# Products of embedded fields on VectorE: repeated fields read from SBUF instead of from a PSUM copy

## Chip, cores and metric

One core of a Trainium2 chip runs the whole program. The metric is the time of one execution on the device in microseconds. The profile is taken from one such execution; its span runs from the first recorded instruction to the last.

## The reference

A recommendation tower: 32 embedding tables are gathered for 1024 rows, two layers of a compressed interaction network are formed from the products of all pairs of fields, and a three-layer network ends in one number per row.

```
e = stack([tbl_f[ids[:, f]] for f in range(32)], axis=1)      # (1024, 32, 32)
# layer 1: cur0 = relu(einsum over pairs of fields, filter_0)
z   = einsum('bhd,bmd->bhmd', x0, prev)                       # prev = x0, then cur0
cur = relu(einsum('bpd,pn->bnd', z.reshape(b, h*m, d), W[0])) # 128 maps
# layer 2: the same with prev = cur0 and filter_1
z = sum over d of concat(cur0, cur1)                          # (1024, 256)
h = concat([z, dense_ctx]); h = relu(h @ W_top1 + b_top1); h = relu(h @ W_top2 + b_top2)
y = h @ W_top3                                                # all in fp32
```

## The kernel before

The batch is cut into 8 tiles of 128 rows and the width of 32 into steps of 4, which makes 64 groups. A group has 512 columns (4 values of d times 128 rows). All engines run the same group loop, and a group's second layer runs beside the first layer of the group after it.

**Layer 2 of a group G** has 8 steps. In each step TensorE makes four fills (`fill`, three matmuls each, L911 to L913): two into banks for ScalarE, two into banks for VectorE. ScalarE scales its two banks by the fields (L597, eight activations of 128 columns) into the tile `scaled`; VectorE scales and adds its two (L767, eight operations) into another part of `scaled`. ScalarE has two banks only, so the next step's fills wait for its scaling (`fill_scaled`). GpSimd folds `scaled` together: a transfer that adds upper parts onto lower ones (`add_by_transfer`, L392), `add_chain` (L400), `fold_levels` (two adds on L411, a wide and a narrow one, then L417), and `pool_group` (L425 to L433). ScalarE's scaling of the group behind writes where the folds have read, and waits for them (`folded`, `transferred`): steps 2 and 6 wait for the wide add of L411, steps 3 and 7 for L417.

**Layer 1 of group G + 1** lies between these steps. The fields of group G + 2 are transposed, stored to DRAM and loaded again by SyncE (`spread_group`): first `repeated`, each field repeated four times down the partitions, then the five blocks of `pairs` with fields shifted by a distance. ScalarE's `copy_repeated` (L550) copies half of `repeated` (256 columns) into the PSUM bank `spread`, after its scaling of steps 0 and 2. VectorE's `make_pairs` (L728), after its own steps 0 and 2, multiplies the half of all five blocks in place: in0 is `pairs` in SBUF, in1 the copied half in `spread`, read once for each block. ScalarE then rounds the products (`round_pairs`, L559, one activation a half, and `take_last`, L567) after its step 3, and VectorE subtracts to get the rests (`take_rests`, L734, in0 `pairs`, in1 `rounded`, both in SBUF) after its step 3. TensorE contracts the rounded products after its step 4 (`contract_rounded`, L850 and L851) and the rests after step 5 (L854, L832). ScalarE and VectorE split the sum into a high and a low part (L543, L740) for the fills of the next group.

**GpSimd's order in a group** is: transfer of duo 0 (L392), two gathers (L384), a wait for VectorE's rests (`rests_ready`), fold of the duo before (L411, L411, L417), L400, L425 to L433; then transfer of duo 1, fold of duo 0, two gathers, L400. In every eighth group `fold_pooled` adds two adds (L439, L442) between the fold and the gathers. The gathers end with group 51, since 48 of the 256 are issued ahead of the loop and each group issues four.

Of the kernel before, what the change touches and what calls it, by code (L numbers as in the profile page):

```python
# [28 lines left out]
P = 128  # L29
# [6 lines left out]
BLOCKS = 5  # L36
# [25 lines left out]

ROUNDED = 0
FULL_AFTER, HIGH_AFTER, RESTS_AFTER, LAST_CONTRACT_AFTER = 4, 4, 5, 6
REPEAT_AFTER = [0, 2]
LAST_COPIES, ROUND_AFTER, REST_AFTER = 3, 3, 3

FILTER_REST, PAIR_REST = 1, 2
HALF = COLS // 2
# [8 lines left out]
def positive(count):  # L78

    return not isinstance(count, int) or count > 0  # L80
# [12 lines left out]
def loads(G, par):  # L93

    return G // 2 + par


def dlrm_tower(nc, dense, ids, tables, w_top1, b_top1, w_top2, b_top2, w_top3, filter0, filter1, out):
    fp32, fp32r, int32 = mybir.dt.float32, mybir.dt.float32r, mybir.dt.int32
    ALU, ACT, AX = mybir.AluOpType, mybir.ActivationFunctionType, mybir.AxisListType  # L100

    with ExitStack() as ctx:
        def sb(name, shape, dt=fp32):
            return ctx.enter_context(nc.sbuf_tensor(name, shape, dt))

        def pb(name, dt=fp32):
            return ctx.enter_context(nc.psum_tensor(name, [P, COLS], dt))

        def sem(name):
            return ctx.enter_context(nc.semaphore(name))  # L110
# [17 lines left out]
        repeated = sb("repeated", [P, 2, COLS])  # L128
# [48 lines left out]
        s_banks, v_banks = inner[0:S_RING], inner[S_RING:RING]  # L177
        maps_sum = pb("maps_sum")


        spread = pb("spread")
        repeated_half = spread[:, 0:HALF]
        turned_fields = maps_sum[:, 0:P]
        turned = [spread, maps_sum]

# [23 lines left out]
        turned_stored = sem("turned_stored")  # L209
        repeated_loaded = [sem(f"repeated_loaded{par}") for par in range(2)]  # L210
        moved_loaded = [[sem(f"moved_loaded{par}_{t}") for t in range(BLOCKS)] for par in range(2)]
        repeated_copied = sem("repeated_copied")
        pairs_ready = sem("pairs_ready")
        last_high_ready = sem("last_high_ready")
        masks_ready = sem("masks_ready")
# [265 lines left out]
        def _(act):  # L481
# [32 lines left out]
            def fields_can_be_taken(G):  # L514
                act.wait_ge(rows_gathered, (G // GROUPS_OF_BT + 1) * (16 * FIELDS))
                if positive(G - 1):

                    act.wait_ge(chain_added, (G - 1) * (DUOS * V_ADDS))
                    act.wait_ge(fill_scaled, (G - 1) * (TILES * S_FILLS))

            def take_fields(G, par):
                nc.scalar.activation(fields[:, par, :, :], rows_of(G), ACT.Copy).then_inc(fields_ready, 1)

            def early_can_be_taken(G):
                act.wait_ge(rows_gathered, (G // GROUPS_OF_BT + 1) * (16 * FIELDS))
                if positive(G - 1):
                    act.wait_ge(fields_turned, G - 1)

            def take_early(G):
                nc.scalar.activation(early[:, :, :], embedded[:, :, bass.ds(G * TILES, TILES)],  # L530
                                     ACT.Copy).then_inc(early_ready, 1)
# [11 lines left out]
                nc.scalar.activation(maps_high[:, par, :], maps_sum[:, :],  # L543
                                     ACT.Relu).then_inc(maps_high_ready, 1)

            def copy_repeated(G, par, half):

                act.wait_ge(repeated_loaded[par], loads(G, par) * 16)
                act.wait_ge(pairs_ready, (G - 1) * 2 + BLOCKS + half)
                nc.scalar.activation(repeated_half, repeated[:, par, half * HALF:(half + 1) * HALF],  # L550
                                     ACT.Copy).then_inc(repeated_copied, 1)

            def round_pairs(G, par, half):

                act.wait_ge(pairs_ready, (G - 1) * 2 + BLOCKS + half + 1)
                if half == 0:
                    act.wait_ge(block_contracted, G * BLOCKS)
                cols = slice(half * HALF, (half + 1) * HALF)
                nc.scalar.activation(rounded[:, 0:FULL - ROUNDED, cols], pairs[:, par, ROUNDED:FULL, cols],  # L559
                                     ACT.Copy).then_inc(pairs_rounded, 1)  # L560
# [19 lines left out]
            def group(G, par, more1, more2):  # L580
                for step in range(STEPS):
                    duo, i = step // S_FILLS, step % S_FILLS
                    if i == 0 and positive(G):
                        act.wait_ge(transferred[duo], G * 16)
                    if i in FOLDED_FOR and positive(G):

                        act.wait_ge(folded, G * (DUOS * FOLDS) + (FOLDED_FOR[i] + (duo - DUOS) * FOLDS))
                    if more1 and step == FIELDS_AFTER:
                        fields_can_be_taken(G + 1)
                    if more2 and step == EARLY_AFTER:  # L590
                        early_can_be_taken(G + 2)
                    for a in range(2):
                        j = duo * 2 + a
                        act.wait_ge(inner_ready, G * SLOTS + (step * 4 + a + 1))
                        for c in range(UNIT_H):
                            at = (REGIONS[i] * UNIT_H + c) * MAPS
                            last = nc.scalar.activation(scaled[:, duo, a, at:at + MAPS],  # L597
                                                        s_banks[a][:, c * MAPS:(c + 1) * MAPS], ACT.Copy,
                                                        scale=fields[:, par, j, i * UNIT_H + c:i * UNIT_H + c + 1])
                        last.then_inc(fill_scaled, 1)  # L600
                    for half in range(2):
                        if more1 and step == REPEAT_AFTER[half]:
                            copy_repeated(G + 1, 1 - par, half)
                    if more2 and step == EARLY_AFTER:
                        take_early(G + 2)
                    if more2 and step == TURNED_AFTER:
                        take_turned(G + 2)
                    if more1 and step == FIELDS_AFTER:
                        take_fields(G + 1, 1 - par)
                    if more1 and step == ROUND_AFTER:  # L610
                        round_pairs(G + 1, 1 - par, 0)
                        round_pairs(G + 1, 1 - par, 1)
                        take_last(G + 1, 1 - par)
                    if not more1 and step == HALF_COPY_AFTER:
                        copy_half(0)
                    if more1 and step == MAPS_AFTER:
                        take_maps(G + 1, 1 - par)
# [45 lines left out]
        def _(dve):  # L663
# [56 lines left out]
            def make_pairs(G, par, half):  # L720

                if half == 0:
                    for t in range(BLOCKS):
                        dve.wait_ge(moved_loaded[par][t], loads(G, par) * 16)
                dve.wait_ge(repeated_copied, (G - 1) * 2 + half + 1)
                blocks = pairs[:, par, :, half * HALF:(half + 1) * HALF]
                again = repeated_half.rearrange("p (o c) -> p o c", o=1).to_broadcast((P, BLOCKS, HALF))
                nc.vector.tensor_tensor(blocks, blocks, again, ALU.mult).then_inc(pairs_ready, 1)  # L728

            def take_rests(G, par, first):  # L730
# [304 lines left out]
```

## Time and profile before

| | us |
|---|---|
| median of 2 runs | 1715.85 (1715.74 to 1715.95) |
| profiled execution | 1715.73, span 1713.9 |
| TensorE busy | 1676.1 (98%) |
| TensorE's weight loads busy | 1332.9 (78%) |
| VectorE busy | 1539.8 (90%) |
| ScalarE busy | 1413.8 (82%) |
| GpSimd busy | 1413.5 (82%) |

The granted clock of TensorE is at full speed in all forty slices of the page. A row of the groups gives line, engine, operation, output and inputs with their shapes, the count, the busy time and the mean of one, and behind the bar the idle time of the engine just ahead of them with what ended it. A row in order of time gives start and duration in us, merged where neighbours have one line ("x8"), and in brackets the idle time before it. L384 and L392 on GpSimd are the times in which it writes the transfers' descriptors.

### The profile page before, as it was taken

The numbers are of one execution on the slowest core, as the hardware profiler recorded it, in microseconds if no ns is written. First come the engines' busy times: TensorE is split into PE (matmuls) and PEld (weight loads), VectorE is DVE, ScalarE is ACT, GpSimd is POOL, SyncE is SP. The second block draws the span as 40 slices with busy tenths as digits, with TensorE's granted clock in tenths as the row PEclk, the third lists the DMA queues.
The fourth block names the chain that finished last, engine by engine and source line by source line (L and its number), as shares of the span: only waits on it lengthen the run. The fifth ranks groups of instructions, "written<-read, shape, count | busy, mean of one in ns | idle before, by whom it ended". The sixth has DMA issues, their size and how long they took to land.

```text
span 1713.9 us, 35333 instructions
## 1 busy us (share of the span) xinstructions
PE 1676.1 (98%) x7163; PEld 1332.9 (78%) x7163; DVE 1539.8 (90%) x4457; ACT 1413.8 (82%) x4710; POOL 1413.5 (82%) x1174
## 2 busy tenths in 40 slices
PE   2999999999999999999999999999999999999999
PEld 1788888888888888888888888888888888888884
DVE  3899999999999999999999999999999999999983
ACT  2788888888888888888888888888888888888883
POOL 7688888988998898898898898898898876566565
PEclk9999999999999999999999999999999999999999
DMA  4565666666566566566566566666656656656631
GB/s 104 128 151 128 144 150 136 138 147 143 132 146 150 127 147 154 124 148 158 120 149 153 127 147 147 136 138 147 141 133 146 148 128 147 149 119 151 153 68 20
DMA packets 121831, 232.36 MB, mean 136 GB/s; under 512 B 17784, under 2 KB 39608, under 8 KB 121801
## 3 DMA queue, kind: packets, MB, share of 16 engines
q0 software_dynamic: 42736, 120.74, 38.7%
q1 hardware_dynamic: 78242, 110.57, 20.0%
q10 hardware_dynamic: 823, 0.75, 0.1%
q14 instruction: 24, 0.20, 0.0%
q8 instruction: 6, 0.10, 0.0%
HBM read 107.22 MB, written 8.26 MB: 67 GB/s over the span
## 4 chain that ended last, share of the span: by engine, by line
PE 95%; POOL 3%; issue 1%; DVE 0%; ACT 0%; DMA 0%; POOLq 0%; DVEq 0%
PE inner L911 27%; PE inner L913 27%; PE inner L912 27%; PE maps_sum L854 3%; PE maps_sum L851 3%; PE maps_sum L850 3%; POOL embedded L384 1%; PE maps_sum L832 1%; POOL scaled L411 1%; PE inner L892 1%; PE inner L983 0%; PE maps_sum L821 0%; POOL scaled L400 0%; POOL total L425 0%; POOL total L417 0%
## 5 line engine op out<-in xcount | busy, mean ns | idle before, releaser
L597 ACT ACTIVATE scaled<-inner,fields 128x128 f32<-128x128 f32 x4096 | 1114.9, 385 | 232.6 <-PE inner L913 207.1
L767 DVE SCALAR_TENSOR_TENSOR scaled<-inner,fields,scaled 128x128 f32<-128x128 f32 x4096 | 1105.3, 345 | 116.7 <-PE inner L913 86.2
L911 PE MATMUL inner<-filter_high,maps_low 128*128 128x512 f32 x2048 | 814.0, 397 | 1.0 <-DVE maps_low L740 1.0
L913 PE MATMUL inner<-filter_high,maps_high 128*128 128x512 f32 x2048 | 808.4, 395 | 0.0
L912 PE MATMUL inner<-filter_low,maps_high 128*128 128x512 f32 x2048 | 807.5, 394 | 0.0
L411 POOL TENSOR_TENSOR scaled<-scaled 128x1024 f32<-128x1024 f32 (+1 forms) x256 | 507.8, 1984 | 55.3 <-DVE rests L734 45.2
L911 PEld LDWEIGHTS inner<-filter_high,maps_low 128*128 128x128 f32 x2048 | 385.4, 188 | 101.1 <-issue 9.8
L913 PEld LDWEIGHTS inner<-filter_high,maps_high 128*128 128x128 f32 x2048 | 385.2, 188 | 90.5
L912 PEld LDWEIGHTS inner<-filter_low,maps_high 128*128 128x128 f32 x2048 | 386.1, 189 | 86.1
L384 POOL DMA_INDIRECT embedded<-in_tbl,ids_all x256 | 371.3, 1450 | 72.9 <-issue 67.6
L392 POOL DMA_DIRECT2D scaled<-scaled x127 | 166.3, 1309 | 128.1 <-ACT scaled L597 125.1
L728 DVE TENSOR_TENSOR pairs<-pairs,spread 128x1280 f32<-128x1280 f32 x126 | 186.9, 1483 | 0.0
L734 DVE TENSOR_TENSOR rests<-pairs,rounded 128x2560 fp32r<-128x2560 f32 (+1 forms) x64 | 178.3, 2786 | 0.8 <-ACT rounded L567 0.8
L559 ACT ACTIVATE rounded<-pairs 128x1024 fp32r<-128x1024 f32 x126 | 129.9, 1092 | 0.0
L417 POOL TENSOR_TENSOR total<-scaled 128x256 f32<-128x256 f32 x128 | 94.5, 738 | 10.0
L400 POOL TENSOR_TENSOR scaled<-scaled 128x256 f32<-128x256 f32 x128 | 99.9, 780 | 0.2
L851 PE MATMUL maps_sum<-rounded,filter_high 128*128 128x512 f32 x252 | 99.0, 393 | 0.0
L850 PE MATMUL maps_sum<-rounded,filter_low 128*128 128x512 f32 x252 | 99.0, 393 | 0.0
L425 POOL TENSOR_SCALAR total<-total 128x512 f32<-128x512 f32 x64 | 95.6, 1494 | 0.1
L854 PE MATMUL maps_sum<-rests,filter_high 128*128 128x512 f32 x252 | 68.9, 395 | 0.0
L854 PEld LDWEIGHTS maps_sum<-rests,filter_high 128*128 128x128 f32 x252 | 47.3, 188 | 11.4
L850 PEld LDWEIGHTS maps_sum<-rounded,filter_low 128*128 128x128 f32 x252 | 47.3, 188 | 11.1
(88 smaller groups left out, 659.9 us busy)
## 6 DMA issues: line engine op xcount, KB each, us to landing
scaled<-scaled POOLq DMA_DIRECT2D x127, 896.0 KB, 7.4
pairs<-wrapped_fields SPq DMA_DIRECT2D x313, 256.0 KB, 8.3
repeated<-wrapped_fields SPq DMA_DIRECT2D x63, 256.0 KB
wrapped_fields<-early_t SPq DMA_DIRECT2D x126, 64.0 KB
embedded<-in_tbl,ids_all POOLq DMA_INDIRECT x256
top<-in_W_top SPq DMA_DIRECT2D x2, 256.0 KB, 7.9
top<-in_W_top SPq DMA_DIRECT2D x1, 512.0 KB, 6.0
pairs<-wrapped_fields ACTq DMA_DIRECT2D x2, 256.0 KB, 5.0
```

The lines of the kernel that those rows point to most:

```text
L384: pool.indirect_dma_start(embedded[:, f, bt * WIDTH:(bt + 1) * WIDTH], None, tables[f][:, :], bass.IndirectOffsetOnAxis(ap=ids_all[:, bt, ...
L392: pool.dma_start(tiles[:, :, MAPS:UPPER], tiles[:, :, UPPER + MAPS:2 * UPPER], accum_op=ALU.add).then_inc(transferred[n % DUOS], 16)
L411: nc.gpsimd.tensor_tensor(tiles[:, :, 0:width], tiles[:, :, 0:width], tiles[:, :, width:2 * width], ALU.add).then_inc(folded, 1)
L597: last = nc.scalar.activation(scaled[:, duo, a, at:at + MAPS], s_banks[a][:, c * MAPS:(c + 1) * MAPS], ACT.Copy, scale=fields[:, par, j, i ...
L728: nc.vector.tensor_tensor(blocks, blocks, again, ALU.mult).then_inc(pairs_ready, 1)
L734: nc.vector.tensor_tensor(rests[:, first - ROUNDED:, :], pairs[:, par, first:, :], rounded[:, first - ROUNDED:, :].bitcast(fp32), ALU.subt ...
L767: nc.vector.scalar_tensor_tensor(out=acc, in0=v_banks[step % 2 * 2 + a][:, c * MAPS:(c + 1) * MAPS], scalar=fields[:, par, duo * 2 + a, h: ...
L850: nc.tensor.matmul(maps_sum[:, :], filter0_low[:, at, :], rounded[:, at, :], start=(t == 0), stop=False)
L854: nc.tensor.matmul(maps_sum[:, :], filter0_high[:, at, :], rests[:, at, :], start=False, stop=False).then_inc(block_contracted, 1)
L911: nc.tensor.matmul(y[:, :], low, filter1_high[:, cols], start=True, stop=False)
L912: nc.tensor.matmul(y[:, :], high, filter1_low[:, cols], start=False, stop=False)
L913: nc.tensor.matmul(y[:, :], high, filter1_high[:, cols], start=False, stop=True).then_inc(inner_ready, 1)
```

## The change

`copy_repeated`, its two places in ScalarE's group, its semaphore and the name `repeated_half` are removed. `make_pairs` reads the half straight from `repeated`, the SBUF tile that the load fills, and waits for that load (`repeated_loaded`) once a group, at half 0. The order of all other work stays.

```diff
--- before.py
+++ after.py
@@ -62,7 +62,6 @@
 
 ROUNDED = 0
 FULL_AFTER, HIGH_AFTER, RESTS_AFTER, LAST_CONTRACT_AFTER = 4, 4, 5, 6
-REPEAT_AFTER = [0, 2]
 LAST_COPIES, ROUND_AFTER, REST_AFTER = 3, 3, 3
 
 FILTER_REST, PAIR_REST = 1, 2
@@ -177,9 +176,7 @@
         s_banks, v_banks = inner[0:S_RING], inner[S_RING:RING]
         maps_sum = pb("maps_sum")
 
-
         spread = pb("spread")
-        repeated_half = spread[:, 0:HALF]
         turned_fields = maps_sum[:, 0:P]
         turned = [spread, maps_sum]
 
@@ -209,7 +206,6 @@
         turned_stored = sem("turned_stored")
         repeated_loaded = [sem(f"repeated_loaded{par}") for par in range(2)]
         moved_loaded = [[sem(f"moved_loaded{par}_{t}") for t in range(BLOCKS)] for par in range(2)]
-        repeated_copied = sem("repeated_copied")
         pairs_ready = sem("pairs_ready")
         last_high_ready = sem("last_high_ready")
         masks_ready = sem("masks_ready")
@@ -543,13 +539,6 @@
                 nc.scalar.activation(maps_high[:, par, :], maps_sum[:, :],
                                      ACT.Relu).then_inc(maps_high_ready, 1)
 
-            def copy_repeated(G, par, half):
-
-                act.wait_ge(repeated_loaded[par], loads(G, par) * 16)
-                act.wait_ge(pairs_ready, (G - 1) * 2 + BLOCKS + half)
-                nc.scalar.activation(repeated_half, repeated[:, par, half * HALF:(half + 1) * HALF],
-                                     ACT.Copy).then_inc(repeated_copied, 1)
-
             def round_pairs(G, par, half):
 
                 act.wait_ge(pairs_ready, (G - 1) * 2 + BLOCKS + half + 1)
@@ -598,9 +587,6 @@
                                                         s_banks[a][:, c * MAPS:(c + 1) * MAPS], ACT.Copy,
                                                         scale=fields[:, par, j, i * UNIT_H + c:i * UNIT_H + c + 1])
                         last.then_inc(fill_scaled, 1)
-                    for half in range(2):
-                        if more1 and step == REPEAT_AFTER[half]:
-                            copy_repeated(G + 1, 1 - par, half)
                     if more2 and step == EARLY_AFTER:
                         take_early(G + 2)
                     if more2 and step == TURNED_AFTER:
@@ -722,9 +708,9 @@
                 if half == 0:
                     for t in range(BLOCKS):
                         dve.wait_ge(moved_loaded[par][t], loads(G, par) * 16)
-                dve.wait_ge(repeated_copied, (G - 1) * 2 + half + 1)
+                    dve.wait_ge(repeated_loaded[par], loads(G, par) * 16)
                 blocks = pairs[:, par, :, half * HALF:(half + 1) * HALF]
-                again = repeated_half.rearrange("p (o c) -> p o c", o=1).to_broadcast((P, BLOCKS, HALF))
+                again = repeated[:, par, half * HALF:(half + 1) * HALF].rearrange("p (o c) -> p o c", o=1).to_broadcast((P, BLOCKS, HALF))
                 nc.vector.tensor_tensor(blocks, blocks, again, ALU.mult).then_inc(pairs_ready, 1)
 
             def take_rests(G, par, first):
```

## Rows read from the trace of the kernel before

**Rows 1.** The page: busy time of each engine, and the chain that ended last.
```profile
PE 1676.1 (98%) x7163; PEld 1332.9 (78%) x7163; DVE 1539.8 (90%) x4457; ACT 1413.8 (82%) x4710; POOL 1413.5 (82%) x1174
...
PE 95%; POOL 3%; issue 1%; DVE 0%; ACT 0%; DMA 0%; POOLq 0%; DVEq 0%
```

**Rows 2.** Waits of TensorE over the span: waiting line, releaser, us in total, times, longest.
```profile
PE maps_sum L883 <- POOL early_t L450: 31.8, 1, 31.8
...
PE inner L911 <- DVE maps_low L740: 1.0, 1, 1.0
```

**Rows 3.** Groups of instructions by line (busy us, mean ns, idle before), and L734's forms.
```profile
L597 ACT ACTIVATE scaled<-inner,fields 128x128 f32<-128x128 f32 x4096 | 1114.9, 385 | 232.6 <-PE inner L913 207.1
...
L728 DVE TENSOR_TENSOR pairs<-pairs,spread 128x1280 f32<-128x1280 f32 x126 | 186.9, 1483 | 0.0
...
L550 ACT ACTIVATE spread<-repeated 128x256 f32<-128x256 f32 x126 | 55.4, 439 | 0.0
...
L734 DVE TENSOR_TENSOR rests<-pairs,rounded x64: 693/2819/2824, 51.3 to 1645.4; 128x2560 fp32r<-128x2560 f32 x63, 128x512 fp32r<-128x512 f32 x1
```

**Rows 4.** VectorE in order of time: start, duration (us), line; the two products, L734.
```profile
796.90 1.49 DVE L728 TENSOR_TENSOR pairs<-pairs,spread 128x1280 f32<-128x1280 f32 x1
...
802.44 1.48 DVE L728 TENSOR_TENSOR pairs<-pairs,spread 128x1280 f32<-128x1280 f32 x1
...
805.90 2.82 DVE L734 TENSOR_TENSOR rests<-pairs,rounded 128x2560 fp32r<-128x2560 f32 x1
```

**Rows 5.** GpSimd in order of time, in the same group.
```profile
796.68 1.29 POOL L411 TENSOR_TENSOR scaled<-scaled 128x512 f32<-128x512 f32 x1
...
801.30 0.77 POOL L400 TENSOR_TENSOR scaled<-scaled 128x256 f32<-128x256 f32 x1
803.43 1.33 POOL L392 DMA_DIRECT2D scaled<-scaled  x1 [1.36 <-ACT scaled L597]
805.07 1.08 POOL L384 DMA_INDIRECT embedded<-in_tbl,ids_all  x1 [0.30 <-issue]
806.45 3.13 POOL L384 DMA_INDIRECT embedded<-in_tbl,ids_all  x1 [0.30 <-issue]
809.56 2.45 POOL L411 TENSOR_TENSOR scaled<-scaled 128x1024 f32<-128x1024 f32 x1
...
812.09 1.29 POOL L411 TENSOR_TENSOR scaled<-scaled 128x512 f32<-128x512 f32 x1
```

**Rows 6.** ScalarE and TensorE's weight loads in order of time, in the same group.
```profile
800.17 0.44 ACT L550 ACTIVATE spread<-repeated 128x256 f32<-128x256 f32 x1
...
802.97 2.06 ACT L559 ACTIVATE rounded<-pairs 128x1024 fp32r<-128x1024 f32 x2
...
805.53 2.17 ACT L597 ACTIVATE scaled<-inner,fields 128x128 f32<-128x128 f32 x8
...
812.12 2.18 ACT L597 ACTIVATE scaled<-inner,fields 128x128 f32<-128x128 f32 x8 [1.58 <-PE inner L913]
...
805.40 0.19 PEld L850 LDWEIGHTS maps_sum<-rounded,filter_low 128*128 128x128 f32 x1
...
807.93 0.19 PEld L911 LDWEIGHTS inner<-filter_high,maps_low 128*128 128x128 f32 x1
...
814.67 0.19 PEld L911 LDWEIGHTS inner<-filter_high,maps_low 128*128 128x128 f32 x1
```

**Rows 7.** L384 over the span (min/median/max ns), and one in the prologue.
```profile
L384 POOL DMA_INDIRECT embedded<-in_tbl,ids_all x256: 940/1076/3172, 2.9 to 1385.4; - x128
...
51.27 0.69 DVE L734 TENSOR_TENSOR rests<-pairs,rounded 128x512 fp32r<-128x512 f32 x1 [0.79 <-ACT rounded L567]
...
51.52 1.25 POOL L384 DMA_INDIRECT embedded<-in_tbl,ids_all  x1 [0.30 <-issue]
```

**Rows 8.** GpSimd in order of time, in a group without gathers.
```profile
1617.57 1.21 POOL L392 DMA_DIRECT2D scaled<-scaled  x1 [4.72 <-ACT scaled L597]
1622.95 2.40 POOL L411 TENSOR_TENSOR scaled<-scaled 128x1024 f32<-128x1024 f32 x1 [4.17 <-DVE rests L734]
```

## Prediction

> **What bounds the kernel now.** I read the page's busy times and its chain first: TensorE is busy 1676.1 of 1713.9 us, and the chain runs on it for 95% [rows 1]. Then TensorE's waits: the largest, 31.8 us, stands ahead of the loop, and the fills have one of 1.0 in the whole span [rows 2]. So nothing that ScalarE, VectorE or GpSimd does late reaches the end yet, and nothing that they do sooner can help. The change can only cost, and it costs where one of them becomes so late that TensorE stands. The question is therefore how much room each of TensorE's waits has. For that I read one group in the middle of the loop on each engine [rows 4 to 6].
>
> **What is removed.** 126 ScalarE copies of 439 ns, 55.4 us in all [rows 3]. ScalarE's scaling copies sat idle 232.6 us, 207.1 of it for TensorE's fills [rows 3]: the time taken off one queue goes into these waits. Worth 0 in the loop, at most one copy (0.4 us) before the first group. With the copies go 126 waits of VectorE for them; in their place comes one wait a group for the load. The load is issued ahead of the five loads of the shifted fields, which VectorE waits for anyway: 0.
>
> **What is changed.** 126 products had one input in SBUF and one in PSUM; now both come from SBUF. Their own length: L728 takes 1.483 us for 1280 elements. The nearest row with both inputs in SBUF is L734, 693 ns for 512 and 2819 ns for 2560 elements [rows 3]; that is 1.038 ns an element and 0.162 us fixed, so 1.49 us for 1280. Length alone: 0.01 us a product, 126 times, on an engine that isn't the bound: 0.
>
> **What the two SBUF inputs do to GpSimd.** This is where I put the cost. L734 is the one instruction of the loop with two SBUF inputs, so I looked at what GpSimd does beside it. A gather (L384) has a median of 1.08 us; the longest has 3.17 [rows 7]. In the group shown one starts at 806.45, inside L734 (805.90 to 808.72), and ends at 809.58, 0.86 us after it; the gather before it started at 805.07, ahead of L734, and took 1.08 [rows 4, 5]. In the prologue the short L734 (51.27 to 51.96) meets a gather at 51.52 that ends 0.81 us after it [rows 7]. So GpSimd work that reads SBUF is held until a VectorE instruction with two SBUF inputs is through, and a gather which has started first is not held. No row shows a GpSimd TENSOR_TENSOR in that place; it reads 128x1024 and more, so I take it to be held in the same way. The bounds: not held at all (0), or held for each whole product (1.49 us, twice a group).
>
> Now the group with the products in this role, each time read off a row and shifted:
> - Product half 0 runs 796.90 to 798.39 [rows 4]. GpSimd's fold (L411) started at 796.68 and needs 1.29 [rows 5]. If it is held while the product runs, it ends about 1.4 to 1.5 later, and all behind it shifts.
> - The next add (L400) stood at 801.30 for 0.77 [rows 5]; shifted it would start near 802.75, inside product half 1 (802.44 to 803.92 [rows 4]). It starts at 803.92 and ends at 804.69.
> - The transfer (L392) started at 803.43 after 1.36 of idle time [rows 5]; now it starts at 804.69, so 1.26 late. Its idle time no longer absorbs the delay.
> - The first gather moves from 805.07 to 806.33. It was ahead of L734's start (805.90); now it's caught, and ends at 808.72 + 0.86 = 809.58. The second follows with the 0.30 that lies between gathers and the median's 1.08 [rows 5, 7]: 810.96. The fold L411, which started at 809.56 [rows 5], starts 1.40 late.
> - ScalarE's scaling at 812.12 writes where the wide part of that fold has read; the fold's narrow part starts at 812.09 [rows 5, 6], so there is no room at all. It ends at 814.30 (812.12 + 2.18); 1.40 later that is 815.70. TensorE's weight load of the fill that overwrites its bank is at 814.67 [rows 6]: TensorE waits 1.0 us.
> - The next group starts 1.0 later for TensorE and 1.4 later for GpSimd. Its fold then begins 0.4 later against product half 0, so just behind it, is held again, and L400 again falls into half 1: the same 1.0 comes back in each group.
>
> Gathers stand in 52 groups (256 less the 48 ahead of the loop, four a group). The first has no fold beside its product: 51 groups. In the last twelve GpSimd idles 4.72 ahead of the transfer and 4.17 ahead of the fold [rows 8], more than two products: 0. The sum is at most 51 x 1.0 = 51 us. For the first six groups or so I take 0.3 each instead (second rival: VectorE's delay keeps GpSimd's pattern favourable until the adds of fold_pooled push it back): 6 x 0.3 + 45 x 1.0 = 47. The profiled execution took 1715.7 us on its own count (span 1713.9), the median is 1715.85: 1715.85 + 47 = 1763.
>
> The Trainium skill, "SBUF — State Buffer", section "Who interferes with whom", says that a VectorE instruction with two SBUF inputs contends with a GpSimd instruction that reads SBUF, and that whichever issues first has the shared port for its whole length while the other blocks. The first half agrees with the stretched gathers (3.13 beside 1.08 [rows 5]). The second half is seen only from one side: no row has such a VectorE instruction behind a GpSimd fold. By it the first product would wait for the fold's end; that is the second rival below.
>
> **The rivals.**
> - Nothing is held that matters (a fold is not stopped, or only bit by bit): all as before, 1715.5. For it: no row has a GpSimd add beside L734, and the gather is another kind of work. Against: the gathers' rows. It decides from a GpSimd delay below 0.83: then the first gather (805.07) still starts before 805.90 and nothing reaches the fold. This is the case that isn't slower. 0.20.
> - VectorE is the one that waits: product half 0 starts when the fold ends, 797.97 (796.68 + 1.29), 1.07 late. Half 1 then ends at 804.99. ScalarE's second rounding copy, which ended at 805.03 [rows 6], waits for it; the scaling behind it goes from 805.53 to 806.6 and ends at 808.8 instead of 807.70, and the weight load at 807.93 [rows 6] stands 1.0. But L400 now fits in front of half 1, the gathers slip in ahead of L734, and the fold is only 0.3 later; so GpSimd gains 0.7 on TensorE, the next product waits 0.4, and it settles at 0.3 a group: 51 x 0.3 = 15, 1731. For it: the fold starts 0.22 ahead of the product. Against: a push of 1 us to GpSimd, as the two extra adds of every eighth group, ends the pattern for good. 0.22, with 1722 to 1745.
> - GpSimd's delays (main case), 1745 to 1785: 0.50.
> - GpSimd becomes the bound itself: both products held in full, 2.97, less the 1.36 idle: 1.6 x 51 = 82, 1797. For it: a held transfer as well, of which there is no row. 0.06.
> - Faster by more than 2%: TensorE would have to be faster; only a shorter pitch of its matmuls could do it. 0.02.
>
> **How the numbers follow.** 2% (34 us) is about what a measurement of this kernel can tell from no change. Slower by over 2% (above 1750): nearly all of the main case, 0.47, the bound case 0.06, and a rest of 0.05 from the second rival's upper part: 0.58. Faster 0.02. Within: 0.40. The range reaches from the case without any effect (1714) to the upper end of the main case (1785); it leaves out the bound case and the tail. The main case's own range is 1745 to 1785.
>
> **What would show it.** In the profile after: the means of L384 and L411 above those of before; L728 at about 1.48 us if it is never held, with some of 2.5 if the fold goes first; a new row in TensorE's waits, "PE inner L911" on ScalarE's L597 of some 45 us and 50 times (in the second rival about 15, or on L850); PE's share of busy time down to about 95%; ScalarE's L597 idle for "POOL scaled L411" instead of for TensorE; GpSimd's idle time ahead of L392 mostly gone in the groups with gathers. Wrong would make it: L411 and L400 keeping their means beside the products, or a hold that ends early enough for the first gather to start ahead of L734.

## The result and the profile after

| | before | after |
|---|---|---|
| median of 2 runs, us | 1715.85 | 1780.10 (1780.03 to 1780.17) |
| ratio of the times | | 1.0375, 95% interval 1.0358 to 1.0391 |
| span of the profiled execution | 1713.9 | 1778.3 |
| TensorE busy | 1676.1 (98%) | 1707.2 (96%) |
| GpSimd busy | 1413.5 (82%) | 1555.8 (87%) |
| ScalarE busy | 1413.8 (82%) | 1368.6 (77%) |
| VectorE busy | 1539.8 (90%) | 1569.7 (88%) |

The change costs 64 us. Below, an instruction is "held" or "caught" when it has to stand until an instruction of the other engine is through; the profile shows this as a longer duration. ScalarE is 45 us less busy, as its copies are gone, and GpSimd is 142 us busier with the same 1174 instructions. The line numbers of the kernel after are 4 to 14 lower: the scaling L597 is L586, the folds L411 are L407, the adds L417 and L400 are L413 and L396, the transfer L392 is L388, the gather L384 is L380, the product L728 is L714, the rests L734 are L720, the fills L911 to L913 are L897 to L899.

The page of the kernel after, its busy times, its chain and its costliest groups:

```profile
PE 1707.2 (96%) x7163; PEld 1323.3 (74%) x7163; DVE 1569.7 (88%) x4457; ACT 1368.6 (77%) x4584; POOL 1555.8 (87%) x1174
...
PE 78%; POOL 13%; ACT 4%; issue 3%; DVE 1%; DMA 0%; POOLq 0%; ACTq 0%; DVEq 0%
...
L586 ACT ACTIVATE scaled<-inner,fields 128x128 f32<-128x128 f32 x4096 | 1117.4, 391 | 333.1 <-POOL scaled L407 166.6
...
L407 POOL TENSOR_TENSOR scaled<-scaled 128x1024 f32<-128x1024 f32 (+1 forms) x256 | 567.8, 2218 | 56.7 <-DVE rests L720 46.6
...
L380 POOL DMA_INDIRECT embedded<-in_tbl,ids_all x256 | 386.8, 1511 | 72.6 <-issue 67.2
...
L388 POOL DMA_DIRECT2D scaled<-scaled x127 | 166.4, 1310 | 49.0 <-ACT scaled L586 49.0
...
L714 DVE TENSOR_TENSOR pairs<-pairs,repeated 128x1280 f32<-128x1280 f32 x126 | 209.3, 1661 | 0.0
...
L396 POOL TENSOR_TENSOR scaled<-scaled 128x256 f32<-128x256 f32 x128 | 157.5, 1230 | 0.2
```

Against [rows 1] TensorE has lost 17 points of the chain, 10 of them to GpSimd. Against [rows 3] the product's mean is 1.66 instead of 1.48 us, and the scaling's largest idle time is for the fold (166.6 us) where it was for TensorE. L396's mean was 0.78 us, L407's 1.98. The transfer was idle 128.1 us ahead and now 49.0.

Waits of TensorE and of its weight loads over the span (waiting line, releaser, us in total, times, longest):

```profile
PE inner L897 <- ACT scaled L586: 29.5, 50, 0.7
...
PEld inner L897 <- ACT scaled L586: 88.9, 153, 1.1
```

In [rows 2] the fills had one wait of 1.0 us. The new one has the predicted pair of lines and the predicted count of 50 (29.5 us on the fills' matmuls, 88.9 on their weight loads, which wait first). The 29.5 us lie below the 45 that were forecast for this row; TensorE's busy time is also 31.1 us longer with the same 7163 matmuls. One group of the loop, of VectorE and GpSimd in order of time; it answers to [rows 4, 5]:

```profile
858.89 1.49 DVE L714 TENSOR_TENSOR pairs<-pairs,repeated 128x1280 f32<-128x1280 f32 x1
...
864.44 1.88 DVE L714 TENSOR_TENSOR pairs<-pairs,repeated 128x1280 f32<-128x1280 f32 x1
...
868.32 2.81 DVE L720 TENSOR_TENSOR rests<-pairs,rounded 128x2560 fp32r<-128x2560 f32 x1
...
885.61 1.49 DVE L714 TENSOR_TENSOR pairs<-pairs,repeated 128x1280 f32<-128x1280 f32 x1
...
859.03 2.51 POOL L407 TENSOR_TENSOR scaled<-scaled 128x512 f32<-128x512 f32 x1
...
864.86 2.06 POOL L396 TENSOR_TENSOR scaled<-scaled 128x256 f32<-128x256 f32 x1
...
866.87 1.33 POOL L388 DMA_DIRECT2D scaled<-scaled  x1
...
868.51 3.56 POOL L380 DMA_INDIRECT embedded<-in_tbl,ids_all  x1 [0.30 <-issue]
...
873.34 3.79 POOL L407 TENSOR_TENSOR scaled<-scaled 128x1024 f32<-128x1024 f32 x2
```

And of ScalarE and TensorE's weight loads, which answers to [rows 6]:

```profile
866.36 1.06 ACT L548 ACTIVATE rounded<-pairs 128x1024 fp32r<-128x1024 f32 x1 [0.28 <-DVE pairs L714]
...
875.88 2.18 ACT L586 ACTIVATE scaled<-inner,fields 128x128 f32<-128x128 f32 x8 [3.33 <-POOL scaled L407]
...
877.08 0.19 PEld L897 LDWEIGHTS inner<-filter_high,maps_low 128*128 128x128 f32 x1 [1.05 <-ACT scaled L586]
```

From one product half 0 to the next are 26.72 us (858.89 to 885.61). Half 0 holds the narrow fold: it starts at 859.03, needs 1.29, and ends at 861.54, 1.16 behind the product. Half 1 holds the add L396: 2.06 instead of 0.77. So the transfer has no idle time in front of it, the first gather (868.51) comes behind the start of the rests (868.32) and takes 3.56, the second follows, and the fold for which ScalarE's step 6 waits starts at 873.34, 2.2 us behind the rests' end at 871.13; before, 0.84 (809.56 - 808.72 [rows 4, 5]). ScalarE idles 3.33 for it and TensorE's weight load 1.05. One thing isn't in the working: half 1 itself takes 1.88 instead of 1.49, and the second rounding copy waits for it (0.28).

Over the loop, from one product half 0 to the next, a group takes 25.44 us on average in the kernel before. In the kernel after the first two still do, and from the third on 50 groups are longer: 43 take 26.7 to 26.8 (1.31 more), the six in which `fold_pooled` runs 26.3 (0.87 more, with half 1 at 1.48), and one 27.46 (2.0 more). Together that is 64 us. The groups without gathers take 25.4 again.

### The profile page after: what moved, and what is told of

It reads as the page before. It is cut to its first block, busy times and chain, and to the rows that moved or that the text cites. A ratio compares the mean times of both kernels' runs of the same rounds, so it can differ in the third digit from the quotient of the medians.

```text
span 1778.3 us, 35021 instructions
## 1 busy us (share of the span) xinstructions
PE 1707.2 (96%) x7163; PEld 1323.3 (74%) x7163; DVE 1569.7 (88%) x4457; ACT 1368.6 (77%) x4584; POOL 1555.8 (87%) x1174
## 4 chain that ended last, share of the span: by engine, by line
PE 78%; POOL 13%; ACT 4%; issue 3%; DVE 1%; DMA 0%; POOLq 0%; ACTq 0%; DVEq 0%
PE inner L897 23%; PE inner L899 22%; PE inner L898 22%; POOL scaled L407 4%; POOL embedded L380 4%; ACT scaled L586 4%; PE maps_sum L840 3%; PE maps_sum L836 3%; PE maps_sum L837 3%; POOL scaled L396 1%; POOL total L421 1%; POOL total L413 1%; POOL scaled L388 1%; DVE scaled L753 1%; PE inner L878 1%
## 5 line engine op out<-in xcount | busy, mean ns | idle before, releaser
L586 ACT ACTIVATE scaled<-inner,fields 128x128 f32<-128x128 f32 x4096 | 1117.4, 391 | 333.1 <-POOL scaled L407 166.6
L897 PE MATMUL inner<-filter_high,maps_low 128*128 128x512 f32 x2048 | 827.9, 404 | 34.0 <-ACT scaled L586 29.5
L899 PE MATMUL inner<-filter_high,maps_high 128*128 128x512 f32 x2048 | 808.8, 395 | 0.0
L407 POOL TENSOR_TENSOR scaled<-scaled 128x1024 f32<-128x1024 f32 (+1 forms) x256 | 567.8, 2218 | 56.7 <-DVE rests L720 46.6
L897 PEld LDWEIGHTS inner<-filter_high,maps_low 128*128 128x128 f32 x2048 | 385.1, 188 | 178.0 <-ACT scaled L586 88.9
L899 PEld LDWEIGHTS inner<-filter_high,maps_high 128*128 128x128 f32 x2048 | 385.2, 188 | 90.8
L380 POOL DMA_INDIRECT embedded<-in_tbl,ids_all x256 | 386.8, 1511 | 72.6 <-issue 67.2
L388 POOL DMA_DIRECT2D scaled<-scaled x127 | 166.4, 1310 | 49.0 <-ACT scaled L586 49.0
L714 DVE TENSOR_TENSOR pairs<-pairs,repeated 128x1280 f32<-128x1280 f32 x126 | 209.3, 1661 | 0.0
L720 DVE TENSOR_TENSOR rests<-pairs,rounded 128x2560 fp32r<-128x2560 f32 (+1 forms) x64 | 177.6, 2775 | 0.8 <-ACT rounded L556 0.8
L396 POOL TENSOR_TENSOR scaled<-scaled 128x256 f32<-128x256 f32 x128 | 157.5, 1230 | 0.2
L548 ACT ACTIVATE rounded<-pairs 128x1024 fp32r<-128x1024 f32 x126 | 136.0, 1087 | 14.2 <-DVE pairs L714 13.5
L413 POOL TENSOR_TENSOR total<-scaled 128x256 f32<-128x256 f32 x128 | 107.1, 836 | 10.0
L726 DVE SCALAR_TENSOR_TENSOR maps_low<-maps_sum,maps_high 128x512 fp32r<-128x512 f32 (+1 forms) x65 | 44.1, 680 | 16.3 <-ACT maps_high L539 16.3
```

Of the source, the lines that this page charges most:

```text
L380: pool.indirect_dma_start(embedded[:, f, bt * WIDTH:(bt + 1) * WIDTH], None, tables[f][:, :], bass.IndirectOffsetOnAxis(ap=ids_all[:, bt, ...
L388: pool.dma_start(tiles[:, :, MAPS:UPPER], tiles[:, :, UPPER + MAPS:2 * UPPER], accum_op=ALU.add).then_inc(transferred[n % DUOS], 16)
L396: nc.gpsimd.tensor_tensor(tiles[:, :, 0:width], tiles[:, :, 0:width], tiles[:, :, UPPER:UPPER + width], ALU.add).then_inc(folded, 1)
L407: nc.gpsimd.tensor_tensor(tiles[:, :, 0:width], tiles[:, :, 0:width], tiles[:, :, width:2 * width], ALU.add).then_inc(folded, 1)
L720: nc.vector.tensor_tensor(rests[:, first - ROUNDED:, :], pairs[:, par, first:, :], rounded[:, first - ROUNDED:, :].bitcast(fp32), ALU.subt ...
L897: nc.tensor.matmul(y[:, :], low, filter1_high[:, cols], start=True, stop=False)
```

## Experiments

All times are medians, with the ratio to the kernel before on the same chip.

**Put the edit's two halves apart.** First the new source with the old copies kept:

```diff
-                again = repeated_half.rearrange("p (o c) -> p o c", o=1).to_broadcast((P, BLOCKS, HALF))
+                again = repeated[:, par, half * HALF:(half + 1) * HALF].rearrange(...).to_broadcast((P, BLOCKS, HALF))
```

> The kernel before with one edit: the product reads `repeated` in SBUF; ScalarE's 126 copies and VectorE's waits for them stay (nobody reads the copies). Theory (GpSimd and VectorE hold each other when the product has two SBUF inputs, and GpSimd's lateness reaches TensorE through ScalarE's step 6): 1780 within 3 us, L411 and L400 means as in the kernel after (2.2 and 1.2 us). Rival (the cost comes from ScalarE's queue without the copies, or from the new wait for the load): 1716.

Measured 1780.1 us (1.0377, 1.036 to 1.0394), the time of the kernel after. Its groups, from the page, are those of the kernel after under the old line numbers:

```profile
L411 POOL TENSOR_TENSOR scaled<-scaled 128x1024 f32<-128x1024 f32 (+1 forms) x256 | 568.3, 2220 | 56.4 <-DVE rests L734 46.3
...
L400 POOL TENSOR_TENSOR scaled<-scaled 128x256 f32<-128x256 f32 x128 | 157.4, 1229 | 0.3
```

Then the copies' removal alone (against the kernel after). The products read what stands in the PSUM bank, so the repeated fields are left out of them:

```diff
-                again = repeated[:, par, half * HALF:(half + 1) * HALF].rearrange(...).to_broadcast((P, BLOCKS, HALF))
+                again = spread[:, 0:HALF].rearrange("p (o c) -> p o c", o=1).to_broadcast((P, BLOCKS, HALF))
```

> The kernel after with one edit: the product reads the PSUM bank, which nothing fills any more (the right repeated fields are left out, so the products are of other numbers). It has the change's removal alone. Theory: 1716 within 2 us. Rival (removal or new wait costs): 1780.

Measured 1715.7 (0.9998, 0.9989 to 1.0008). The whole loss lies in where the second input comes from; 55.4 us less on ScalarE are worth nothing, and so is the wait that was moved.

**One half of the products at a time.** In the kernel before, `copy_repeated` runs for the other half only (half 1 for the first run, half 0 for the second) and VectorE waits accordingly:

```diff
-                        if more1 and step == REPEAT_AFTER[half]:
+                        if more1 and half == 1 and step == REPEAT_AFTER[half]:
...
-                dve.wait_ge(repeated_copied, (G - 1) * 2 + half + 1)
+                if half == 1:
+                    dve.wait_ge(repeated_copied, G)
+                else:
+                    dve.wait_ge(repeated_loaded[par], loads(G, par) * 16)
...
-                again = repeated_half.rearrange(
+                source = repeated_half if half == 1 else repeated[:, par, half * HALF:(half + 1) * HALF]
+                again = source.rearrange(
```

> Half 0 of the products reads SBUF, half 1 the PSUM copy. Theory: the fold's narrow part beside half 0 is held 1.2 us or holds the product, but the add L400 is no longer caught by half 1 and the transfer L392 starts within 0.1 us of its old time, so little comes through: 1716 to 1731, nearest 1725. Rival (each held product or fold costs by itself): 1748, half of the loss.

> Half 1 reads SBUF, half 0 the PSUM copy. Theory: L400 has ended 0.4 us ahead of half 1, so it isn't caught and nothing is late: 1716 to 1720. Rival (each product costs by itself): 1748.

Measured 1726.4 (1.0063, 1.0046 to 1.008) and 1721.4 (1.0032, 1.002 to 1.0045). 10.5 and 5.4 us, together 16, where both halves cost 64: the loss is in how the two follow each other. The first run also shows the direction that no row of before had, VectorE behind a GpSimd fold (first the wait of the rounded products' weight loads, then in order of time):

```profile
PEld maps_sum L854 <- ACT rounded L559: 9.4, 18, 0.5
...
132.10 4.30 POOL L411 TENSOR_TENSOR scaled<-scaled 128x1024 f32<-128x1024 f32 x2
...
135.32 2.42 DVE L732 TENSOR_TENSOR pairs<-pairs,repeated 128x1280 f32<-128x1280 f32 x1
...
136.47 1.88 POOL L417 TENSOR_TENSOR total<-scaled 128x256 f32<-128x256 f32 x1
```

The narrow fold is the last 1.29 of the merged row, so it runs to 136.40. The product starts at 135.32 and takes 2.42, that is 0.94 more than 1.48: the hold ends at 136.26, 0.14 ahead of the end that GpSimd records. Behind it the add L417 is held in turn (1.88 instead of 0.74). In this run 18 groups take 25.9 to 26.1 us, all with half 0 at 2.27 to 2.42, and the 18 waits of the first row are TensorE's for the rounded products, which are late by this hold. In the second run the groups cost nothing but each eighth, where `fold_pooled` has pushed L400 beside half 1:

```profile
268.42 1.48 DVE L732 TENSOR_TENSOR pairs<-pairs,repeated 128x1280 f32<-128x1280 f32 x1
...
268.42 2.07 POOL L400 TENSOR_TENSOR scaled<-scaled 128x256 f32<-128x256 f32 x1
```

**Move the gathers.** If the fold is late because a gather is caught by the rests, taking the gathers out from between should give the time back. The even turn's two gathers go behind the odd turn's:

```diff
                 if n % DUOS == 0:
-                    for bt, f in rows[first:first + GATHERS]:
-                        gather(bt, f)
...
-                    for bt, f in rows[first:first + GATHERS]:
-                        gather(bt, f)
                     add_chain(n)
+                    for bt, f in rows[first - GATHERS:first + GATHERS]:
+                        gather(bt, f)
```

> The kernel after with GpSimd's order changed alone: the even turn's two gathers leave their place ahead of the fold and stand with the odd turn's two, behind L400. All products still have two SBUF inputs and GpSimd has the same work. Theory (the loss is GpSimd's lateness at the fold that ScalarE's step 6 waits for, through a gather caught by the rests): the fold starts as soon as the rests are through, TensorE no longer stands: 1716 to 1722. Rival (the loss is in the held instructions themselves, wherever they stand, or GpSimd has too much work for a group): 1760 or more.

> The kernel before with the same move of the gathers: the control for the run above. TensorE has no waits there, so both theories give 1716.

The control gave 1716.1 (1.0, 0.9991 to 1.001). The run itself gave 1762.3 (1.0262, 1.0245 to 1.0279), which is the rival's number. Its trace in the middle of the loop shows why:

```profile
877.53 1.48 DVE L712 TENSOR_TENSOR pairs<-pairs,repeated 128x1280 f32<-128x1280 f32 x1
...
877.70 2.18 POOL L380 DMA_INDIRECT embedded<-in_tbl,ids_all  x1 [0.30 <-issue]
...
881.00 2.81 DVE L718 TENSOR_TENSOR rests<-pairs,rounded 128x2560 fp32r<-128x2560 f32 x1
...
881.44 3.19 POOL L380 DMA_INDIRECT embedded<-in_tbl,ids_all  x1 [0.30 <-issue]
```

Two gathers are caught now, one by half 1 (2.18) and, since four in a row last too long, the fourth by the rests (3.19). The move hadn't taken away the cause, only placed it elsewhere. At the start of the same run it did work: half 0 follows half 0 by 25.50 us (237.22 to 262.72), and then by 26.54, in the group with the first adds of `fold_pooled` (265.02); from the second group behind it on it is 26.3 in nearly each group.

```profile
237.22 1.80 DVE L712 TENSOR_TENSOR pairs<-pairs,repeated 128x1280 f32<-128x1280 f32 x1
...
262.72 1.75 DVE L712 TENSOR_TENSOR pairs<-pairs,repeated 128x1280 f32<-128x1280 f32 x1
...
289.26 2.35 DVE L712 TENSOR_TENSOR pairs<-pairs,repeated 128x1280 f32<-128x1280 f32 x1
```

So the pattern of this kernel has two stable forms, and one push of GpSimd moves it to the slow one. The next version was made from that: L400's add first, three gathers in the odd turn, one in the even turn behind the fold and the add.

```diff
                 if n % DUOS == 0:
-                    for bt, f in rows[first:first + GATHERS]:
-                        gather(bt, f)
...
                     add_chain(n)
+                    for bt, f in rows[first:first + 1]:
+                        gather(bt, f)
...
-                    for bt, f in rows[first:first + GATHERS]:
-                        gather(bt, f)
                     add_chain(n)
+                    for bt, f in rows[first - 1:first + GATHERS]:
+                        gather(bt, f)
```

> The kernel after with GpSimd's order changed so that none of its gathers should stand beside the rests: in the odd turn L400's add first and then three gathers, in the even turn one gather behind the fold and the add, none ahead of it. All products keep two SBUF inputs, all work is done. Theory: of four gathers one is caught, by product half 1; nothing is caught by the rests, the fold starts at their end, and product half 0 meets the end of the narrow fold by some 0.3 as in the groups without gathers: 1716 to 1727. Rival (GpSimd has too much work for a group once two of its instructions are caught, wherever): 1755 or more, as with four gathers in the odd turn.

Measured 1730.0 (1.0082, 1.0066 to 1.0099), 3 above the range that was given. All 126 products still have two SBUF inputs, all work is done, and 50 of the 64 us are back:

```profile
855.66 1.87 DVE L714 TENSOR_TENSOR pairs<-pairs,repeated 128x1280 f32<-128x1280 f32 x1
...
861.76 2.15 POOL L380 DMA_INDIRECT embedded<-in_tbl,ids_all  x1 [0.30 <-issue]
...
865.05 2.82 DVE L720 TENSOR_TENSOR rests<-pairs,rounded 128x2560 fp32r<-128x2560 f32 x1
...
867.97 2.40 POOL L407 TENSOR_TENSOR scaled<-scaled 128x1024 f32<-128x1024 f32 x1 [1.41 <-DVE rests L720]
```

Half 0 still waits 0.38 for the fold's end and one gather is caught by half 1, but the fold waits for the rests (1.41 idle) instead of coming behind them, and the group costs nothing (25.5 us). What is left of the loss, 14 us, lies in twelve groups: the six in which `fold_pooled` runs (26.6 to 26.7 us) and the one behind each (26.4, once 27.35), where half 0 starts beside a wide fold and takes 2.75 to 3.71 us. Behind them the loop is back at 25.4, so here a push does not stay.

**The 0.39 us of half 1.** In the kernel after, L400's add stands ahead of the gathers in the odd turn:

```diff
-                    for bt, f in rows[first:first + GATHERS]:
-                        gather(bt, f)
                     add_chain(n)
+                    for bt, f in rows[first:first + GATHERS]:
+                        gather(bt, f)
```

> The kernel after with one edit: in the odd turn L400's add stands ahead of the two gathers, so product half 1 meets a gather and not that add. GpSimd's lateness stays, since the second gather starts 0.2 us inside the product and is caught in its place. Theory A (the 0.39 us by which half 1 was longer, 1.88 against 1.49, comes from this add and counts in full in each group): half 1 at 1.49 us and 51 x 0.39 = 20 less than after, 1760. Theory B (a gather holds the product, or the 0.39 is hidden): half 1 stays near 1.9 or the time stays at 1780.

Measured 1761.7 (1.0265, 1.0248 to 1.0282), theory A. Half 1 takes 1.48 again, a gather is caught in the add's place, and the gather at the rests is caught as before. The kernel after shows the same in itself: in the six groups in which `fold_pooled` runs a gather and not the add follows the one that half 1 meets, half 1 takes 1.48, and the group 26.3 us instead of 26.75.

```profile
880.29 1.48 DVE L714 TENSOR_TENSOR pairs<-pairs,repeated 128x1280 f32<-128x1280 f32 x1
...
880.44 2.19 POOL L380 DMA_INDIRECT embedded<-in_tbl,ids_all  x1 [0.30 <-issue]
...
884.30 3.22 POOL L380 DMA_INDIRECT embedded<-in_tbl,ids_all  x1 [0.30 <-issue]
```

**GpSimd's lateness alone.** The kernel before, where no product has two SBUF inputs, with maxima over half of `total` behind the odd turn's fold in groups 0 to 51, two or four of them (cut: the semaphore `relued`, and the wait for it ahead of `pool_group`):

```diff
...
                     fold_levels(n - 1)
+                    if n < 104:
+                        half0 = total[:, n // DUOS % 2, 0:HALF]
+                        for k in range(2):    # 4 in the second run
+                            pool.wait_ge(*((relued, n // DUOS * 2 + k) if k else (folded, n * FOLDS)))
+                            nc.gpsimd.tensor_scalar(out=half0, in0=half0, scalar1=0.0, scalar2=None,
+                                                    op0=ALU.max).then_inc(relued, 1)
```

> The kernel before (no product has two SBUF inputs) with GpSimd made later: two more maxima over 128x256 of `total` behind the odd turn's fold, in groups 0 to 51, an estimated 0.75 us each from L425's 1.49 for 128x512; they change no value. 1.5 us against the 1.36 to 1.44 of idle time ahead of the transfer L392. Theory (GpSimd's lateness costs only once its idle time is used up and the first gather falls into the rests): 1716 to 1720. Rival (each us on GpSimd's queue costs): 1716 + 51 x 1.5 = 1792.

> As the run above with four maxima, 3.0 us: 1.6 more than the idle time, so the transfer is 1.6 late, as it is 1.3 late by the held fold and add in the kernel after. Theory: the first gather is caught by the rests, the second follows, the fold that ScalarE's step 6 waits for is 1.3 to 1.4 late, TensorE stands 1.0 a group as worked out in the prediction: 1760 to 1770, and TensorE waits for ScalarE's L597 some 50 times. What is missing to 1780 is then the 0.39 us that VectorE's own product is held. Rival (TensorE's wait in the kernel after comes by VectorE's held products alone): 1716.

Measured 1758.3 (1.0245, 1.0228 to 1.0262) and 1804.5 (1.0513, 1.0495 to 1.053). Both miss. The estimate of the maximum's length was too small (two take 1.77 us, not 1.5, and four 3.62), and the expectations left out that single groups push GpSimd further. Rows of the run with two, two groups and then one in the middle of the loop:

```profile
195.43 1.08 POOL L385 DMA_INDIRECT embedded<-in_tbl,ids_all  x1 [0.30 <-issue]
...
195.78 2.82 DVE L742 TENSOR_TENSOR rests<-pairs,rounded 128x2560 fp32r<-128x2560 f32 x1
...
208.86 1.34 POOL L393 DMA_DIRECT2D scaled<-scaled  x1 [0.71 <-issue]
...
221.28 2.82 DVE L742 TENSOR_TENSOR rests<-pairs,rounded 128x2560 fp32r<-128x2560 f32 x1
...
221.62 3.43 POOL L385 DMA_INDIRECT embedded<-in_tbl,ids_all  x1 [0.30 <-issue]
...
853.72 2.82 DVE L742 TENSOR_TENSOR rests<-pairs,rounded 128x2560 fp32r<-128x2560 f32 x1
...
853.75 3.74 POOL L385 DMA_INDIRECT embedded<-in_tbl,ids_all  x1 [0.30 <-issue]
```

At 195.43 the first gather is 0.35 ahead of the rests (195.78) and takes 1.08; in these groups half 0 follows half 0 by 25.4 to 25.5 us, no loss with 1.77 us more on GpSimd. One group later GpSimd stands 0.71 us ahead of the transfer at 208.86, for a reason that the profile doesn't show; the kernel before has the same 0.71 in that group (at 208.25) and loses nothing by it. Here the gather starts at 221.62, 0.34 behind the rests at 221.28, and takes 3.43. This stays: at 853.75 it's 0.03 behind 853.72 and takes 3.74, so 1.77 us of work seems to lie just above what would let the loop come back. Each of these groups takes 0.9 us more (26.3 or 26.4). TensorE's loss appears with no product held anywhere.

In the run with four, 45 of the 52 groups with gathers together cost 50 us, 1.1 a group, near the price of the theory. The other seven, the six in which `fold_pooled` runs and the one from 217.67, take 30.5 to 31.7 us and cost 38. In them GpSimd is so late that the add itself (L401) is caught by the rests:

```profile
226.67 3.10 DVE L742 TENSOR_TENSOR rests<-pairs,rounded 128x2560 fp32r<-128x2560 f32 x1
...
226.98 3.37 POOL L401 TENSOR_TENSOR scaled<-scaled 128x256 f32<-128x256 f32 x1
```

In this one ScalarE's next scaling waits 4.33 us for it and TensorE 3.53, and behind that stand TensorE's granted clock is at its lower level, 1.2 GHz (0.50 from 233.00 to 235.60, with matmuls of 0.63 us instead of 0.39). How much of the 5 us a group comes from the clock wasn't taken apart.

**GpSimd's work cut.** The kernel after with the ReLU of layer 2 over one column:

```diff
-                nc.gpsimd.tensor_scalar(out=tile, in0=tile, scalar1=0.0, scalar2=None, op0=ALU.max).then_inc(total_added, 1)
+                nc.gpsimd.tensor_scalar(out=tile[:, 0:1], in0=tile[:, 0:1], scalar1=0.0, scalar2=None, op0=ALU.max).then_inc(total_added, 1)
```

> The kernel after with GpSimd's work cut: L421's maximum runs over one column instead of 512 (the ReLU of layer 2 is left out for the others), an estimated 1.4 us less in each group. All products keep their two SBUF inputs. Theory (GpSimd has no room left, the holds only matter through that): the fold comes earlier, the add is no longer caught by half 1, no second gather is caught: 1716 to 1725. Rival (the holds count by themselves): 1760 to 1780.

Measured 1725.0 (1.0053, 1.0036 to 1.007), the theory's upper end. Half 0 is still held (1.78) and holds L413 (1.87 instead of 0.74), but the transfer has idle time again (0.90) and the first gather gets in ahead of the rests. Such a group costs nothing (25.4 or 25.5 us); the 9 us lie in seven groups of 26.7 to 26.9, the six in which `fold_pooled` runs and the one at 211.37, ahead of which GpSimd stands 1.26 us.

```profile
853.07 1.78 DVE L714 TENSOR_TENSOR pairs<-pairs,repeated 128x1280 f32<-128x1280 f32 x1
...
859.62 1.33 POOL L388 DMA_DIRECT2D scaled<-scaled  x1 [0.90 <-ACT scaled L586]
...
861.26 1.08 POOL L380 DMA_INDIRECT embedded<-in_tbl,ids_all  x1 [0.30 <-issue]
...
862.38 2.81 DVE L720 TENSOR_TENSOR rests<-pairs,rounded 128x2560 fp32r<-128x2560 f32 x1
```

So a held product or add costs nothing by itself as long as GpSimd has time to make it good before the rests.

## Why the prediction was right, and where a term was off

- **What bounds the kernel; the copies' removal at 0; the wait for the load at 0.** Right: 1715.7 with the copies gone.
- **The product's own length.** Right: 1.49 us where nothing holds it; its mean of 1.66 is made of holds.
- **GpSimd work that reads SBUF is held by a product.** Right, and for adds as assumed: L407's narrow part 2.51, L396 2.06.
- **The path: add, transfer without idle time, first gather caught by the rests, fold late, ScalarE's step 6, TensorE's weight load.** Right in each member, by the trace and by the run with the two maxima, where this path alone acts. The price was 1.0 us a group and that run shows 0.9 (26.33 and 26.37 in turn against 25.42 and 25.49).
- **Missing: VectorE's own hold at half 1.** The working had half 1 hold L400 and took its own length as 1.49. It was 1.88, and as VectorE has no idle time from half 0 to the rests, 0.39 went through to them and so to all that waits for them. With the add moved away 18.4 us went (1780.1 to 1761.7). It is in 44 of the 50 slow groups, about 0.4 in each: 0.9 + 0.4 = 1.3 is what an ordinary group takes more.
- **Wrong: six cheap groups at the start.** The forecast took 0.3 for each until `fold_pooled` pushes. The groups are in the slow form from the third on. The cheap form rested on half 0 waiting 1.07 for the fold, as it would in the middle of the loop; in the second group it waited 0.35 (1.83 against 1.48), so the rests (94.09) still started ahead of the second gather (94.39) and caught it. The cheap form exists, in the run with GpSimd's work cut, where half 0 waits 0.2 to 0.3 in nearly each group and the group costs nothing. What also holds is that one push tips the loop for good, but of other kernels: in the run with four gathers in the odd turn it is `fold_pooled`, in the run with two maxima the 0.71 us of one group.
- **The sum.** Forecast 47 us, measured 64. All 50 groups slow instead of 45 and six cheap ones: +3. The price of the path 0.9 instead of 1.0: -5. One group of 27 us: +1. That alone gives 46, what the run without half 1's hold costs; that it meets the forecast is luck, as two errors cancel. The missing hold is the remaining 18.
- **The rivals.** "Nothing is held" falls. "VectorE is the one that waits" is not what the kernel does but is real: half 0 alone in SBUF costs 10.5 us. That this is near its 15 is chance: the rival had 0.3 in each group, the run has about 0.5 in 18 groups and nearly nothing in the others. "GpSimd becomes the bound" came closer than its chance of 0.06: between the groups' start and the gathers GpSimd has no idle time but that between issues. But in that case the time of a group would follow GpSimd's work, and it doesn't: with the add moved away and with the two maxima, where GpSimd's work differs, a slow group takes the same 26.3 or 26.4 us. The caught gather takes in the difference (3.22 against 3.74 us). The held transfer that this rival needed isn't there either (last section).
- **The Trainium skill**, "SBUF — State Buffer", section "Who interferes with whom": the half of its rule that no row of before showed, that VectorE blocks behind a GpSimd instruction that came first, holds too (0.94 us in the run with half 0 in SBUF).

Open: what holds half 1 until the gather's end. It's held 0.39 at the place where the gather has started 0.55 ahead of it and L396 follows the gather at once; a gather with another gather behind it holds nothing (1.48 in each eighth group: gather from 276.39 to 277.47, product from 277.08). L396 is recorded only from 0.42 behind the product's start. The run with four maxima has it once more, with the rests: 3.10 us instead of 2.82, with L401 recorded 0.31 behind their start (226.67, 226.98). Whether the profile puts its start too late, or the end of the gather takes the port, wasn't settled.

## What to carry to other kernels

A copy that looks useless can be what keeps a VectorE instruction and GpSimd from holding each other: before removing one, count the SBUF inputs of the instruction that reads it and look at what GpSimd does in its time. Price such an edit in both directions, the GpSimd work that is held and the VectorE instruction that is held, and follow the lateness to the next place where order decides (here: is the gather ahead of the rests or behind); below that place it's free, above it costs each time. Where two forms of a loop are stable, look for the one irregular group that pushes it over, and ask whether the loop comes back behind it.

## What was not expected of the hardware

The gathers (written by GpSimd, 1.08 us) are held by a VectorE instruction with two SBUF inputs, but the direct transfer isn't: inside a product of the kernel after it took its usual 1.31 us. Eleven transfers of that kernel start inside such an instruction, 0.3 us or more ahead of its end, and take 1.20 to 1.35 us; the 37 of the run with four maxima take at most 1.40.

```profile
90.62 1.48 DVE L714 TENSOR_TENSOR pairs<-pairs,repeated 128x1280 f32<-128x1280 f32 x1
...
91.38 1.31 POOL L388 DMA_DIRECT2D scaled<-scaled  x1 [0.95 <-ACT scaled L586]
```

VectorE's hold by a fold ends 0.13 to 0.14 us ahead of the recorded end of the GpSimd add. And the same maximum over 128x256 costs GpSimd some 0.9 us where 128x512 costs 1.49: halving the width didn't halve the time.
